# Left-over rows copied before the divide, and a reordered hand-over to the MLP, in a fused transformer block

## What was changed

VectorE's copy of the left-over rows of a turn goes ahead of the divide in odd units, and TensorE's value product of the next batch waits for that copy. On GpSimd, in even units 2 to 12 the left-over parts of the attention output (`alt_parts`) come before the residual and the second layer norm's power (`rstd2`). The first layer norm's statistics and powers of groups 4 to 7 are taken by group, in units 1, 3, 5 and 6 (powers in 1, 3, 5 and 7), rather than in two lots of four batches. The normalisation and left-over parts of MLP group 3 move from the MLP's step 0 to unit 15, and those of later groups are one step earlier. On TensorE, the turning back of the last batch moves from step 1 to between the two fc2 products of step 0; in step 1 the last projection comes ahead of the turn of group 3.

```diff
@@ -329,11 +329,10 @@
             nc.gpsimd.memset(vp[:, :, :].rearrange("p r w -> p (r w)"), 0.0).then_inc(slots_set, 1)
             pool.wait_ge(ones_set, 6)
 
-            def rstd(i):
-                lo, hi = LOADS[i]
-                c = slice(lo, hi)
-                pool.wait_ge(ve_ready, i + 1)
-                nc.gpsimd.tensor_tensor(rs[:, c], ve[:, c], mhalf[:, 0:hi - lo], ALU.pow).then_inc(rs_ready, 1)
+            def rstd(g):
+                c = slice(g * GB, (g + 1) * GB)
+                pool.wait_ge(ve_ready, g + 1)
+                nc.gpsimd.tensor_tensor(rs[:, c], ve[:, c], mhalf[:, 0:GB], ALU.pow).then_inc(rs_ready, 1)
 
             def weight_adds(step):
                 n, part = PART_STEPS[step]
@@ -411,8 +410,8 @@
             nc.gpsimd.tensor_copy(k4[:, 2, :], few[:, 4 + PACK:5 + PACK].to_broadcast([P, GT])).then_inc(fourth_set, 1)
 
             for u in range(0, LAST_UNIT + 1):
-                if u in (0, 2, 4):
-                    rstd(3 + u // 2)
+                if u == 0:
+                    rstd(3)
                 if u == 1:
                     pool.wait_ge(bl_in, 16)
                     left_parts(3)
@@ -421,17 +420,21 @@
                 if u >= 2 and turn_group(u + 1) is not None:
 
                     left_parts(turn_group(u + 1))
-                if u == B - 2:
-                    left_parts(GROUPS + 2)
-                if 2 <= u < 4 and is_batch(u):
+                if u >= B - 2:
+                    left_parts(GROUPS + 2 + u - (B - 2))
+
+                rows_first = u % 2 == 0 and 2 <= u < B - 2
+                if rows_first:
                     alt_parts(u)
                 if u < 4:
                     weight_adds(4 + u)
                 if is_batch(u - 2):
                     residual(u - 2)
-                if u in (8, 10, 12):
+                if u in (1, 3, 5, 7):
+                    rstd((u + 7) // 2)
+                if u in (8, 10, 12, 14):
                     rstd2((u - 8) // 2)
-                if (u < 2 or u >= 4) and u < B - 1:
+                if not rows_first and u < B - 1:
                     alt_parts(u)
 
             def residual2(g, p):
@@ -447,9 +450,9 @@
                     residual(B - 2)
                 if g == 1:
                     residual(B - 1)
-                if g + 3 < GROUPS:
-                    rstd2(g + 3)
-                    left_parts(GROUPS + g + 3)
+                if g + 4 < GROUPS:
+                    rstd2(g + 4)
+                    left_parts(GROUPS + g + 4)
                 residual2(g, g % 2)
 
 
@@ -620,7 +623,7 @@
                         modulate(GROUPS + 2, bank(0))
                     if g == 1 and c == 3:
                         attended_copy(B - 1)
-                    if c == (3 if g == 1 else 2) and g + 2 < GROUPS:
+                    if c == (4 if g == 1 else 2) and g + 2 < GROUPS:
                         modulate(GROUPS + g + 2, bank(0))
 
 
@@ -648,16 +651,15 @@
                 v = vp[:, r, :].rearrange("p (j w) -> p j w", w=VSTEP)[:, :, 0:QUADS * TILE]
                 return v.rearrange("p j (a x) -> p a j x", x=TILE)
 
-            def sums(i):
-                lo, hi = LOADS[i]
-                dve.wait_ge(x_in[i], 16)
-                for b in range(lo, hi):
+            def sums(g):
+                dve.wait_ge(x_in[min(g, 4 + (g - 4) // 2)], 16)
+                for b in range(g * GB, (g + 1) * GB):
                     nc.vector.bn_stats(st[:, b, :], xs[:, b, :]).then_inc(stat_step, 1)
 
-            def statistics(i):
-                lo, hi = LOADS[i]
-                if i != 1:
-                    sums(i)
+            def statistics(g):
+                lo, hi = g * GB, (g + 1) * GB
+                if g != 1:
+                    sums(g)
                 for b in range(lo, hi):
                     dve.wait_ge(stat_step, b + 1)
                     nc.vector.bn_aggr(mv[:, b, :], st[:, b, :]).then_inc(mv_ready, 1)
@@ -790,30 +792,36 @@
             for u in range(0, LAST_UNIT + 1):
                 if is_batch(u + 2):
                     row_maxima(u + 2)
-                if u in (1, 3):
-                    statistics(4 + u // 2)
-                if u in (7, 9, 11):
+                if u in (1, 3, 5, 6):
+                    statistics((u + 7) // 2 if u < 6 else 7)
+                if u in (7, 9, 11, 13):
                     statistics2((u - 7) // 2)
                 if u % 2 == 0 and u // 2 + 3 < GROUPS + 3:
                     G = u // 2 + 3
                     if G < GROUPS:
-                        dve.wait_ge(rs_ready, (4, 5, 5, 6, 6)[G - 3])
+                        dve.wait_ge(rs_ready, G + 1)
                     else:
                         dve.wait_ge(rs2_ready, G - GROUPS + 1)
                     normalise(G)
+                if u == B - 1:
+                    dve.wait_ge(rs2_ready, 4)
+                    normalise(GROUPS + 3)
                 if is_batch(u - 2):
                     if u in (2, 6):
                         dve.wait_ge(gates_in[(u - 2) // 4], 16)
                     gate(u - 2)
                 if is_batch(u + 2):
                     add_maxima(u + 2)
+                def left_over():
+                    left_copy(turn_group(u), bank(2)[0:LROWS, GT:GT + GT // 2])
+
+                if turn_group(u) is not None:
+
+                    left_over()
                 if is_batch(u) and u < B - 1:
                     divide(u, bank(3))
                 if is_batch(u + 1):
                     values_copy(u + 1)
-                if turn_group(u) is not None:
-
-                    left_copy(turn_group(u), bank(2)[0:LROWS, GT:GT + GT // 2])
             dve.wait_ge(gates_in[2], 16)
 
             def gate2(g, p, last=False):
@@ -833,15 +841,19 @@
                 if g == 0:
                     divide(B - 1, bank(4)[:, GT:2 * GT])
                     gate(B - 2)
+                if g == 1:
+                    gate(B - 1)
                 if g + 2 < GROUPS:
                     left_copy(GROUPS + g + 2, bank(1)[0:LROWS, 0:GT // 2])
-                if g == 1:
-                    gate(B - 1)
-                if g + 3 < GROUPS:
-                    statistics2(g + 3)
-                    dve.wait_ge(rs2_ready, g + 4)
-                    normalise(GROUPS + g + 3)
-                gate2(g, g % 2, g == GROUPS - 1)
+                if g + 4 < GROUPS:
+                    statistics2(g + 4)
+                if g == 0:
+                    gate2(g, g % 2)
+                if g + 4 < GROUPS:
+                    dve.wait_ge(rs2_ready, g + 5)
+                    normalise(GROUPS + g + 4)
+                if g > 0:
+                    gate2(g, g % 2, g == GROUPS - 1)
 
 
 
@@ -1144,6 +1156,8 @@
                 if turn_group(u) is None and is_batch(u - 1):
                     turned_back()
                 if is_batch(u + 1):
+                    if turn_group(u) is not None:
+                        pe.wait_ge(hl_ready, turn_group(u))
                     value_rows(u + 1)
                 if u == B - 2:
                     pe.wait_ge(ex_ready, 2 * B)
@@ -1154,51 +1168,46 @@
             pe.wait_ge(w2_in, 48)
             for g in range(GROUPS):
                 def next_hidden(c):
-                    if (g, c) > (1, 3):
-                        if c < 4:
-                            pe.wait_ge(g_ready, NCH * g if c == 0 else NCH * (g - 1) + c + 1)
-                        else:
-                            pe.wait_ge(g_ready, NCH * g + 1 if g > 1 else NCH)
-                        hidden(g, c)
+                    if c < 4:
+                        pe.wait_ge(g_ready, NCH * g if c == 0 else NCH * (g - 1) + c + 1)
+                    else:
+                        pe.wait_ge(g_ready, NCH * g + 1 if g > 1 else NCH)
+                    hidden(g, c)
 
                 def turn_ahead():
-                    if g == 1:
-                        pe.wait_ge(att_copied, 2 * B)
                     pe.wait_ge(ht_ready, GB * (GROUPS + g + 2))
                     pe.wait_ge(hl_ready, GROUPS + g + 1)
                     turn(GROUPS + g + 2, bank(0)[:, 0:GT], bank(1)[0:LROWS, 0:GT // 2].bitcast(BF16))
 
-                if g > 1:
-                    pe.wait_ge(ht_ready, GB * (GROUPS + g + 1))
-                    pe.wait_ge(hl_ready, GROUPS + g)
-                next_hidden(0)
                 if g == 0:
                     pe.wait_ge(ot_copied, B)
                     turn_result(B - 1, bank(4)[:, GT:2 * GT])
                     pe.wait_ge(att_copied, 2 * (B - 1))
                     pe.wait_ge(pr_ready, B - 2)
                     project(B - 2)
-                if g == 1:
-                    pe.wait_ge(at_ready, B)
-                    pe.wait_ge(alt_ready, 2 * B)
-                    pe.wait_ge(ht_ready, GB * (GROUPS + 3))
-                    turn_back(B - 1)
-                next_hidden(1)
-                next_hidden(2)
-                if 0 < g < GROUPS - 2:
-                    turn_ahead()
-                next_hidden(3)
-                if g == 0:
 
```

(17 more changed lines are left out.)

## The computation

```python
ada = silu(t_emb) @ w_ada + b_ada
shift_a, scale_a, gate_a, shift_f, scale_f, gate_f = split(ada, 6)
x = x + gate_a * attn(ln(x) * (1 + scale_a) + shift_a)      # softmax attention, w_qkv, w_proj
h = ln(x) * (1 + scale_f) + shift_f
h = gelu(h @ w_fc1 + b_fc1, tanh form) @ w_fc2 + b_fc2
out = x + gate_f * h
```

## Baseline

| quantity | value |
|---|---|
| time, median of 3 runs (lowest to highest) | 159.56 us (159.26 to 159.66) |
| profiled execution: its time; its span | 159.56 us; 157.5 us |
| TensorE (PE) busy | 145.7 us, 93% |
| VectorE (DVE) busy | 97.6 us, 62% |
| ScalarE (ACT) busy | 91.5 us, 58% |
| GpSimd (POOL) busy | 82.4 us, 52% |
| chain that ended last, by engine | PE 70%, DVE 13%, POOL 9%, issue 3%, ACT 2% |
| PE busy in 30 to 60, 60 to 90, 90 to 108 us | 29.3 of 30, 29.1 of 30, 16.7 of 18 us |
| PE busy in 113 to 119.4, 119.4 to 155 us | 4.4 of 6.4, 35.3 of 35.6 us |

### Its profile

One profiled execution on the slowest core, in us unless ns is written; L12 is line 12 of the kernel. 1 busy time (PEld: TensorE's weight loads), 2 busy tenths in 40 slices (PEclk: granted clock), 3 DMA queues, 4 the chain that ended last, 5 costly groups with the idle time before them and its releaser, 6 DMA issues.

```text
span 157.5 us, 4971 instructions
## 1 busy us (share of the span) xinstructions
PE 145.7 (93%) x1941; PEld 116.6 (74%) x1941; DVE 97.6 (62%) x288; ACT 91.5 (58%) x215; POOL 82.4 (52%) x236
## 2 busy tenths in 40 slices
PE   7987898999989999999899899999959999999992
PEld 2665664888778787888687687876749789888982
DVE  6598996787888868886866866742525334321003
ACT  3177957487898558556646646758823633652340
POOL 7117722815877952834834835474376765562110
PEclk9999999999999999999999999999999999999999
DMA  2991530009220156100000000000001101101111
GB/s 80 239 270 37 183 96 4 24 16 246 80 82 9 28 172 130 30 4 19 14 0 21 9 4 0 6 4 0 0 0 42 34 5 40 37 4 37 37 37 37
DMA packets 11832, 8.35 MB, mean 53 GB/s; under 512 B 1097, under 2 KB 11138, under 8 KB 11810
## 3 DMA queue, kind: packets, MB, share of 16 engines
q1 hardware_dynamic: 11810, 8.05, 18.9%
HBM read 6.23 MB, written 1.20 MB: 47 GB/s over the span
## 4 chain that ended last, share of the span: by engine, by line
PE 70%; DVE 13%; POOL 9%; issue 3%; ACT 2%; POOLq 0%; DVEq 0%; ACTq 0%
PE upper L1212 11%; PE upper L911 8%; PE lower L902 7%; PE upper L892 6%; PE lower L962 6%; PE upper L883 5%; PE upper L962 5%; PE upper L852 3%; DVE nm L723 3%; DVE nm L729 2%; PE lower L939 2%; POOL km L373 2%; PE lower L928 2%; PE upper L918 2%; PE upper L895 2%
## 5 line engine op out<-in xcount | busy, mean ns | idle before, releaser
L503 ACT ACTIVATE ex<-lower 128x1024 f32<-128x1024 f32 x32 | 31.0, 1020 | 22.7 <-PE lower L902 22.7
L723 DVE TENSOR_REDUCE nm<-upper 128x4 f32<-128x512 f32 x32 | 20.6, 684 | 6.3 <-PE upper L895 6.3
L1212 PE MATMUL upper<-w,hg 128*128 128x144 f32 (+2 forms) x160 | 21.0, 285 | 0.0
L1212 PEld LDWEIGHTS upper<-w,hg 128*128 128x128 f32 (+2 forms) x160 | 20.1, 189 | 0.7
L729 DVE TENSOR_REDUCE nm<-upper 128x8 f32<-128x1024 f32 x16 | 19.4, 1213 | 0.0
L553 ACT ACTIVATE hg<-lower 128x256 f32<-128x256 f32 (+1 forms) x21 | 7.9, 382 | 17.2 <-PE lower L963 17.1
L911 PE MATMUL upper<-ex,vp 128*32 128x128 f32 x512 | 17.3, 276 | 0.4 <-DVE nm L723 0.4
L373 POOL TENSOR_TENSOR km<-kt,few 128x768 f32<-128x768 f32 x6 | 8.8, 1469 | 15.2 <-ACT kt L525 15.2
L892 PE MATMUL upper<-km,qt 32*128 32x384 f32 x128 | 14.8, 531 | 0.9 <-DVE qa L737 0.5
L492 ACT ACTIVATE ht<-lower,mod 128x128 f32<-128x128 f32 x32 | 12.9, 458 | 3.7 <-PE lower L878 3.2
L911 PEld LDWEIGHTS upper<-ex,vp 128*32 128x32 f32 x512 | 13.0, 109 | 2.6 <-issue 0.9
(11 more groups left out here) (161 smaller groups left out, 334.8 us busy)
## 6 DMA issues: line engine op xcount, KB each, us to landing
gates<-gate_d SPq DMA_DIRECT2D x1, 1152.0 KB, 8.0
out_x<-yo SPq DMA_DIRECT2D x7, 144.0 KB, 1.9
gates<-gate_d SPq DMA_DIRECT2D x1, 864.0 KB, 6.6
xs<-in_x SPq DMA_DIRECT2D x4, 144.0 KB, 2.6
xs<-in_x SPq DMA_DIRECT2D x2, 288.0 KB, 4.7
bl<-left_d SPq DMA_DIRECT2D x1, 512.0 KB, 4.9
qt<-kt SPq DMA_DIRECT2D x6, 64.0 KB
k<-kt SPq DMA_DIRECT2D x24, 9.0 KB
```

The lines of the kernel that those rows point to most:

```text
L503: nc.scalar.activation(ex[:, b % 2, 2 * i:2 * i + 2, :], lower[:, 2 * i:2 * i + 2, :], ACT.Exp, scale=SCALE).then_inc(ex_ready, 1)
L723: nc.vector.tensor_reduce(nm[:, r, TILE * j + MROW:TILE * j + MROW + 4], bank(4 + j).rearrange("p (h m) -> p h m", h=4), AX.X, ALU.max, ne ...
L1212: mm = nc.tensor.matmul(bank(6 + b)[:, 0:D], hg[0:n, g % 2, c, b * N:(b + 1) * N], w2[0:n, c, :], start=(c == 0), stop=(c == NCH - 1))
```

## A guess before measuring

TensorE was taken to bound the kernel where the change acts, so time is won only where it waits. Sum: 159.56 - 1.7 - 2.0 = 155.86 us; forecast 155.8 us, range 154.6 to 157.4.

## Measured

Run time went down by 1.4%.

The changed kernel takes 157.07 us (median of 5 runs, 156.90 to 157.87). Against the kernel before, run beside it, the ratio is 0.9859 with a 95% interval of 0.9819 to 0.9900, so the change wins 1.4%, or 2.3 us of 159.56 us (1.6 to 2.9 us). The forecast was 3.8 us. The profiled execution is the one of 157.07 us, with a span of 155.3 us.

The account below looks back on a forecast made before the run.

Parts of the forecast that it names:

- The hand-over: Start of the MLP: TensorE's waits of 0.54 us (copy of last batch) and 1.47 us (group 3's parts) go, about 2.0 us.
- GpSimd's order: Units 9 and 11: split rows ahead of residual and power remove both TensorE waits, 1.7 us in all.
- The left-over copy: Odd units: the 0.29 us copy falls where VectorE waits anyway; new place and value product's wait cost 0.2 us at most.
- The way to the other side: Attention units: copy delay costs 2.0 us, unit 6 and powers 1.2 us, 1.7 us gain lost; 160.8 us; slower 0.04.
- The statistics by group: First norm: may remove a 0.5 us wait for shifted queries, but unit 6 may make one like it; counted zero.

## Review

### Why the prediction was right in direction and too large in size

The change won 2.24 us at the hand-over to the MLP, near the 2.0 us forecast. Of the 2.23 us that GpSimd's order and the hand-over won in the units of the attention when nothing else was changed, it kept only 0.38 us. The main cause of that loss is the early left-over copy: TensorE's value product waits for it in seven units, which costs some 1.45 of the 1.85 us lost.

**The hand-over (forecast 2.0 us): right.** The prediction counted TensorE's two waits at the first steps of the MLP, 0.54 and 1.47 us. From the first fc2 product to the end the kernel took 44.44 us before and 42.20 us after. With the hand-over alone it took 157.68 us, and the same 42.20 us there.

**GpSimd's order (forecast 1.7 us): right in its cause, and more than forecast.** Putting the split rows of the attention output ahead of the residual and the power removes both waits of TensorE in units 9 and 11. With only this and the hand-over changed, those two units lost 1.05 and 1.06 us, 2.1 us where 1.7 us of waits were counted. That kernel took 155.79 us, near the 155.8 us forecast for the whole change, but this is in part luck: by its trace the two gains are 4.47 us, where 3.7 us were counted, and its start took 0.29 us longer.

**The left-over copy (forecast 0, at most 0.2 us): wrong, and this is the main cause of the shortfall.** The prediction said that the copy of 0.29 us falls where VectorE waits for TensorE's transposed result, so that its new place and the value product's wait for it would cost 0.2 us at most. In unit 11 of the kernel before, VectorE does wait there, 1.27 us:

```profile
91.46 0.26 DVE L745 RECIPROCAL rd<-lower 128x16 f32<-128x16 f32 x1 [1.27 <-PE lower L928]
```

But it waits that long because TensorE itself is held up by GpSimd, and the change removes that cause. With only the hand-over and GpSimd's order changed, the idle time there is 0.20 us, less than the 0.28 us of the copy:

```profile
88.90 0.41 DVE L739 TENSOR_TENSOR qa<-qt,upper 128x256 f32<-128x256 f32 x1
89.21 0.30 PEld L948 LDWEIGHTS lower<-wm,ht 128*128 128x128 f32 x2
89.52 0.26 DVE L747 RECIPROCAL rd<-lower 128x16 f32<-128x16 f32 x1 [0.20 <-PE lower L937]
```

And TensorE has no slack there: it starts the value product's weight load at 89.21 us, 0.10 us before VectorE ends the shift (L739) behind which the copy would stand. So even a copy that falls wholly into VectorE's idle time comes too late for the value product. In unit 11 of the changed kernel, VectorE reaches the copy at 90.95 us, behind statistics, gate and shift, when TensorE is already at the last product ahead of the value product. Before, the value product waited for nothing on VectorE; now it waits for the copy in all seven odd units that have a turn, 3.2 us on the weight load. In units 7, 9 and 11 that wait is 0.33 us each, and those units are 0.34 to 0.36 us longer than with only the hand-over and GpSimd's order changed. Over units 1 to 3 and 7 to 12, where only the copy makes a difference, this comes to 1.45 us (0.68 and 0.77 us). With the copy put back and its wait taken out, everything else staying changed, the ratio to before falls from 0.9859 to 0.9759, or 1.6 us (the bare medians fall by 0.80 us). Put alone into the kernel before, copy and wait make it slower by 1.0% (0.6 to 1.4%). Moving the copy further back while the value product still waits for it makes the kernel 3.4% slower than the changed one, though the divide then comes earlier; so TensorE's wait is what costs.

The wait isn't a mistake: the copy reads from the PSUM bank (2) into which the value product writes, though from other columns. The Trainium skill's page "PSUM — Partial Sum Buffer", section "PSUM bank collisions raise a hardware error", asks for a semaphore by bank and quadrant of partitions, not by address. No run here shows a collision. In the old order the two were kept apart at no cost, since the copy stood behind a values copy that waits for the value product anyway.

**The way to the other side.** The prediction priced the copy's delay at 0.29 us in each of seven odd units, 2.0 us, and gave it little chance. The size was near the 1.45 to 1.6 us that the early copy cost; of the 1.2 us that it added for unit 6 and the reordered powers at most some 0.4 us came, and GpSimd's order kept its gain. What was missing was a look at VectorE in an odd unit in which TensorE isn't held up by GpSimd: in units 1, 5, 7 and 13 of the kernel before it waits 0.21 to 0.31 us at this place, and in unit 3 not at all.

**The statistics by group (forecast 0).** The saving of up to 0.5 us that the prediction thought possible didn't come: with the statistics by group and the copy put back, TensorE's wait for the shifted queries is 0.5 us as before. VectorE's small addition behind the statistics of unit 3 ends only with GpSimd's large one, for two batches as for four (below). In the changed kernel the wait for the queries is gone only because a longer one, for the copy, stands ahead of it: unit 3 is 0.68 us longer than before, as much as with the copy alone (0.67 us). The wait that the prediction feared in unit 6, where statistics and a normalisation now meet, didn't come either: TensorE doesn't wait there for the shifted queries, and the unit is 0.14 us longer. But units 4 to 6 together are 0.43 us longer than with only the hand-over and GpSimd's order changed, which the copy alone doesn't do. With the copy put back, a normalisation in unit 4 waits 0.42 us for a power that is now late. So up to some 0.4 us of the loss goes with the statistics by group; no run has them alone, and how they cost it in the changed kernel stays open.

The sum of the traces: 2.24 us won at the hand-over, 2.23 us in the units, of which the early copy and the statistics by group take back 1.85 us together (86.23 against 84.38 us), and 0.42 us of spread at the start: 157.5 - 2.24 - 2.23 + 1.85 + 0.42 = 155.3 us, the span.

### What to carry to other kernels

Idle time of an engine behind another engine's wait is not room to put work into, if the same change removes that wait: read the room from a unit in which the wait doesn't occur, and ask too when the engine that is to wait for the work would otherwise start. When a copy out of PSUM moves ahead, look at who else uses its bank: a product that must not meet it inherits the copier's whole queue, not just the 0.28 us of the copy. And when a change has several parts, cost each one against the critical engine as it will be after the others: the two good parts here made 155.79 us without the one that names the change.

### What the runs showed of the hardware

VectorE's addition of 128x2 numbers (L667) has three very different durations in one kernel. The timeline of the kernel after, in units 3, 5 and 6:

```profile
44.44 1.28 POOL L341 TENSOR_TENSOR wlr<-wlt,wlf 99x576 f32<-99x576 bf16 x1
...
44.78 0.97 DVE L667 TENSOR_SCALAR ve<-mv 128x2 f32<-128x2 f32 x1
...
45.88 0.41 DVE L739 TENSOR_TENSOR qa<-qt,upper 128x256 f32<-128x256 f32 x1
46.20 0.28 DVE L773 COPY hl<-lower 99x256 bf16<-99x256 bf16 x1
...
46.54 0.51 PE L951 MATMUL lower<-wm,ht 128*128 128x144 f32 x2 [0.96 <-DVE hl L773]
...
56.50 0.50 POOL L392 TENSOR_TENSOR x<-pr,xs 128x144 f32<-128x144 f32 x1
56.75 0.27 DVE L667 TENSOR_SCALAR ve<-mv 128x2 f32<-128x2 f32 x1
...
62.58 0.17 DVE L667 TENSOR_SCALAR ve<-mv 128x2 f32<-128x2 f32 x1
```

It takes 0.17 us alone and 0.97 us beside GpSimd's addition of 99x576 numbers, and ends 0.03 us after it (45.75 against 45.72 us). The one of 0.27 us ends 0.02 us after GpSimd's residual (57.02 against 57.00 us). In the kernel before, the same instruction for four batches stands beside the same addition of GpSimd:

```profile
43.94 1.28 POOL L342 TENSOR_TENSOR wlr<-wlt,wlf 99x576 f32<-99x576 bf16 x1
...
44.82 0.43 DVE L665 TENSOR_SCALAR ve<-mv 128x4 f32<-128x4 f32 x1
```

It is twice as large, takes less than half as long, and again ends 0.03 us after GpSimd (45.25 against 45.22 us). In unit 3 of the changed kernel the whole VectorE chain, down to the value product's longest wait of 0.96 us, stands behind this. The Trainium skill's page "SBUF — State Buffer", section "Who interferes with whom", tells of a pair of ports that VectorE and GpSimd share as an exclusive lock, which such a `tensor_scalar` can take. The trace agrees: VectorE is stopped until GpSimd's instruction ends, not slowed.

The start before the first scores varied by 0.9 us between profiles with the same TensorE instructions there (10.61 to 11.51 us). It mostly goes with the length of the warm-up products: they start 0.43 us apart at first and about 0.22 us apart later, and the step between the two comes at 4.0 us in the shortest start, while in the longest all twelve keep the slower pace. What sets the step stays open. For comparison, the five runs of the changed kernel spread over 0.97 us.
